# Waits between the first products of each stage removed, fillers of real operands, a reordered opening, and second layers of the picked experts alone

### What is the reference?

```python
h = _layernorm(x) * (1 + ca) + sa
x = x + ga * (attn @ w_o + lat @ w_lo)            # layer 0: q, k, v and lk, lv; rope; causal softmax
h = _layernorm(x) * (1 + cb) + sb
pre = jnp.einsum('bsd,edf->ebsf', h, w1) + b1[:, None, None, :]
act = jnp.stack([jnp.tanh(pre[0]), gelu(pre[1]), silu(pre[2])])
expert_out = jnp.einsum('ebsf,efd->ebsd', act, w2) + b2[:, None, None, :]
top_val, top_idx = jax.lax.top_k(gate_scores, 2)  # gate_scores: b, s, 3
for i in range(2):
    j = top_idx[:, 0, i]                          # the first token picks for the whole entry
    moe_out = moe_out + top_val[..., i:i + 1] * expert_out[j, batch_idx]
x = x + gb * moe_out
...
# layer 1: causal attention with 8 key heads and 32 query heads, then silu(x @ Wg.T) * (x @ Wu.T) @ Wd.T
```

### What does the change do?

All waits of TensorE behind single products at the stage beginnings go. Identity transposes ahead of and between the normalizations become matmuls of 512 columns with real operands, except in the opening. In the opening, three of the four `lv` value tiles are projected at step -1 and the fourth at step 0, the low halves of the first three rotated items are made by VectorE instead of GpSimd, and the exponential's first use is moved ahead by a one-column activation; at step 1, two groups of transposes come behind the projections. In the expert stage the first layers run in the order 0, 2, 1; expert 1 goes to the place of the expert not picked, held in a register read from a small integer tile; only the two picked second layers are multiplied, chosen by register. All three second layers are kept in SBUF, and the gate is multiplied into expert 1's on VectorE instead of GpSimd.

```diff
+def keep_loaded(pe, bank, left, right, times):
+    for _ in range(times):
+        pe.matmul(bank, left, right, start=True, stop=True, skip_group_check=True)
...
 # latent_attention
-            found += [("lv", 0, t) for t in (range(TB) if s == -1 else ())]
+            found += [("lv", 0, t) for t in {-1: range(TB - 1), 0: range(TB - 1, TB)}.get(s, ())]
...
-    first_values = [("lv", 0, t) for t in range(TB)]
+    first_values = [("lv", 0, t) for t in range(TB - 1)]
+    VALUE_BANK = (3, 0, 1)
+    first_ropes = [("q", 0, 0), ("k", 0, 0), ("lk", 0, 0)]
...
+                if s == -1:
+                    act.activation(exp_seed[:], ident[:, 0:1], ACT.Exp)
...
+            def first_low(item):
+                n = rope_place[item]
+                hi, lo = target(item)
+                dve.wait_ge(rope_hi, n)
+                dve.tensor_tensor(lo, turned[:, n % 2], hi.bitcast(F32), ALU.subtract).then_inc(first_rope_lo, 1)
...
                         if c == NC - 1:
                             last.then_inc(proj_done, 1)
-                            pe.wait_ge(proj_done, use[item])
-                        else:
-                            last.then_inc(eased, 1)
-                            pe.wait_ge(eased, len(first_items) * c + first_items.index(item) + 1)
...
-                transposes(s - 1, 1)
-                transposes(s - 1, 2)
+                if s != 1:
+                    transposes(s - 1, 1)
+                    transposes(s - 1, 2)
                 for item in items(s):
                     if item not in first_items:
                         project(item)
-            next_norm.rows_tensor(pe, lambda t: keep_busy(pe, ps_t[:, 0], ident, 8))
+                if s == 1:
+                    transposes(s - 1, 1)
+                    transposes(s - 1, 2)
+            last_unit = U - 1
+            next_norm.rows_tensor(pe, lambda t: keep_loaded(pe, ps_t[:, 0], oT.hi[:, last_unit % OS, 0:P],
+                                                            wo.hi[:, last_unit % WS, :], 4))
...
 # experts
+    SEQUENCE = (0, 2, 1)
+    SLOTS = 2
-        w1, w2 = sc.split("w1", [P, 2, NC, D]), sc.split("w2", [P, 2, FT, D])
+        w1, w2 = sc.split("w1", [P, 2, NC, D]), sc.split("w2", [P, E, FT, D])
-        outputs = [("b2", t) for t in range(TB)] + [(e, t) for e in range(E) for t in range(TB)]
+        outputs = ([("b2", 0), ("b2", 1), ("b2", 2), (0, 0), ("b2", 3)] + [(0, t) for t in range(1, TB)]
+                   + [(1, t) for t in range(TB)])
...
+                        if m == 2 * FT:
+                            act.wait_ge(slots_known, 1)
+                            slot = bass.ds(act.value_load(slots[0:1, 2:3], min_val=0, max_val=2), 1)
+                        to = aT.hi[:, place, f] if place < 2 else aT.hi[:, slot, f, :].rearrange("p a s -> p (a s)")
...
+                def gated_weights(n):
+                    dve.wait_ge(raw_in[n % RAW], 16 * (n // RAW + 1))
+                    dve.tensor_tensor(raw[:, n % RAW, :], raw[:, n % RAW, :], gate, ALU.mult).then_inc(w2_by_vector, 1)
...
-                        if m <= 5:
-                            pe.wait_ge(pre_done, m + 1)
...
-                                pe.wait_ge(pre_done, f + 1)
-                            else:
-                                last.then_inc(eased, 1)
-                                pe.wait_ge(eased, FIRST * c + f + 1)
...
+                def out(i, t, expert):
+                    pe.wait_ge(split_done, piece_n[i + 1, 1, NC - 1] + 1)
+                    pe.wait_ge(a_lo, E * FT)
+                    n = output_n[i, t]
+                    wait(pe, added, n - 2)
+                    for f in range(FT):
+                        w = [half.rearrange("p a d -> p (a d)") for half in w2[:, expert, f, :]]
+                        last = mm3(pe, ps_out[:, n % 3], aT[:, i, f, t * P:(t + 1) * P], w, f == 0, f == FT - 1)
+                    last.then_inc(out_done, 1)
...
-                keep_busy(pe, ps_out[:, 0], ident, 20)
+                pe.wait_ge(split_done, 1)
+                keep_loaded(pe, ps_out[:, 0], w1.hi[:, 0, 0, 0:P], w1.hi[:, 0, 0, :], 9)
                 pre_first()
...
+                pe.wait_ge(slots_known, 1)
+                experts_of = [bass.ds(pe.value_load(slots[0:1, i:i + 1], min_val=i, max_val=i + 1), 1) for i in range(SLOTS)]
...
 # own_attention
-                            pe.wait_ge(proj_done, n + 1)
-                        else:
-                            eased_to[0] += 1
-                            last.then_inc(eased, 1)
-                            pe.wait_ge(eased, eased_to[0])
...
-                keep_busy(pe, ps_acc[:], ident, 20)
+                pe.wait_ge(split_done, 1)
+                keep_loaded(pe, ps_acc[:], wk.hi[:, 0, 0, :], wk.hi[:, 0].rearrange("p c n -> p (c n)"), 9)
...
 # gated_mlp
-                norm.rows_tensor(pe, lambda t: keep_busy(pe, ps_y, ident, 14))
-                keep_busy(pe, ps_y, ident, 14)
+                norm.rows_tensor(pe, lambda t: keep_loaded(pe, ps_y[:], hT.hi[:, 0, 0:P], hT.hi[:, 0, :], 6))
+                keep_loaded(pe, ps_y[:], hT.hi[:, 0, 0:P], hT.hi[:, 0, :], 6)
...
-                    if n < 2 * NC:
-                        pe.wait_ge(used, n + 1)
```

More of the change, by code:

```diff
@@ L535, in _ @@
                         gated_weights(piece)
+                if s == -1:
+                    for piece in found:
+                        split_low(piece)
+                    found = []
                 for item in turning:
                     rotated(item)
-                meanwhile = 0 if len(turning) > 1 or s < 0 else 1
+                turning = [item for item in turning if item not in first_ropes]
+                meanwhile = 0 if len(turning) > 1 else 1
                 for piece in found[:meanwhile]:
@@ L660, in _ @@
                 pT_high(s - 1, 0)
-                first_plain = [item for item in items(s)[:2] if item[0] in ("v", "lv")] if s < 0 else []
+                first_plain = [item for item in items(s)[:3] if item[0] in ("v", "lv")] if s < 0 else []
                 for item in first_plain if s > FIRST_STEP else ():
@@ L703, in out_of_psum @@
                     dve.wait_ge(swap_done, 2 * n)
-                    wait(dve, rope_lo, n - 2)
+                    if n - 2 > len(first_ropes):
+                        dve.wait_ge(rope_lo, n - 2 - len(first_ropes))
+                    else:
+                        wait(dve, first_rope_lo, n - 2)
                     dve.tensor_tensor(turned[:, n % 2], bank, k["cos"][:], ALU.mult).then_inc(bank_free, 1)
@@ L870, in _ @@
                     out_of_psum(item)
+                if s == -1:
+                    first_low(first_ropes[2])
         @block.tensor
@@ L876, in ready @@
                 if is_rope(item):
-                    pe.wait_ge(rope_lo, rope_place[item])
+                    if item in first_ropes:
+                        pe.wait_ge(first_rope_lo, rope_place[item])
+                    else:
+                        pe.wait_ge(rope_lo, rope_place[item] - len(first_ropes))
                 else:
@@ L1057, in experts @@
         row, tops, r_max, beaten = sc.sb("row", [P, E]), sc.sb("tops", [P, 2, TB]), sc.sb("r_max", [P, TB]), sc.sb("beaten", [P, TB])
-        inverse_of, last_pick = sc.sb("inverse_of", [P, 1]), sc.sb("last_pick", [P, E])
+        inverse_of, unpicked, not_second = sc.sb("inverse_of", [P, 1]), sc.sb("unpicked", [P, E]), sc.sb("not_second", [P, E])
+        slot_weight = sc.sb("slot_weight", [P, TB, SLOTS])
+        slots = sc.sb("slots", [P, 3], mybir.dt.int32)
         weight = sc.sb("weight", [P, TB, 4])
@@ L1092, in pre_bank, with weight_target @@
             return ps_out[:, m] if m < FIRST else ps_pre[:, m % 3]
-        pieces = ([(e, 0, c) for e in (0, 1) for c in range(NC)] + [(0, 1, 0), (0, 1, 1)] + [(2, 0, c) for c in range(NC)]
-                  + [(0, 1, 2), (0, 1, 3)] + [(e, 1, c) for e in (1, 2) for c in range(NC)])
+        pieces = ([(e, 0, c) for e in SEQUENCE[:2] for c in range(NC)] + [(0, 1, c) for c in range(NC - 1)]
+                  + [(SEQUENCE[2], 0, c) for c in range(NC)] + [(0, 1, NC - 1)] + [(e, 1, c) for e in (1, 2) for c in range(NC)])
         piece_n = {piece: n for n, piece in enumerate(pieces)}
-        gated_order = [n for n, (e, m, c) in enumerate(pieces) if m]
-        SPLITS = [(6, 7), (8,), (9,), (10,), (11, 12), (13,), (14,), (15,), (16,), (17,), (18,), (19,)]
+        gated_order = [n for n, (e, m, c) in enumerate(pieces) if m and e != 1]
+        vector_gated = [piece_n[1, 1, c] for c in range(NC)]
+        SPLITS = [(6, 7), (8,), (9,), (10, 11), (12, 13), (14,), (15,), (16,), (17,), (18,), (19,), (20,)]
+        def weight_target(piece):
+            e, m, c = piece
+            hi, lo = (w2[:, e, c, :]) if m else w1[:, SEQUENCE.index(e) % 2, c, :]
+            return hi, lo
         with nc.Block() as block:
@@ L1143, in split_high @@
                     e, m, c = pieces[n]
-                    if e >= 2:
```

(86 more changed lines are left out.)

45 lines of the change are left out of this document (25 added, 20 removed).

### Where does the old version spend its time?

One profiled execution on the slowest core, in us unless ns is written; L12 is line 12 of the kernel. 1 busy time (PEld: TensorE's weight loads), 2 busy tenths in 40 slices (PEclk: granted clock), 3 DMA queues, 4 the chain that ended last, 5 costly groups with the idle time before them and its releaser, 6 DMA issues. The chain is left out here.

```text
span 1098.5 us, 17240 instructions; the slowest of 8 cores (1079.0 to 1098.5 us)
## 1 busy us (share of the span) xinstructions
PE 1046.8 (95%) x5318; PEld 869.8 (79%) x5318; DVE 664.2 (60%) x1660; ACT 740.2 (67%) x1680; POOL 650.3 (59%) x520
## 2 busy tenths in 40 slices
PE   6879999999999999999999999999899988999987
PEld 3658888888888888888888888887657857888866
DVE  5256656766775675676578466556654336454546
ACT  5488867876876886787688678667375247566464
POOL 3666856855773685485477477544367238757252
PEclk9989999999999999999999999999999988888888
DMA  8112313231231331313132112120142235645561
GB/s 250 45 29 73 98 53 87 60 94 54 78 106 43 111 88 53 89 52 111 39 92 68 44 54 67 49 68 1 46 133 68 58 87 164 158 119 143 130 195 55
DMA packets 77778, 93.69 MB, mean 85 GB/s; under 512 B 5908, under 2 KB 42644, under 8 KB 77688
## 3 DMA queue, kind: packets, MB, share of 16 engines
q1 hardware_dynamic: 77542, 92.51, 29.8%
q10 hardware_dynamic: 146, 0.07, 0.0%
HBM read 92.04 MB, written 0.26 MB: 84 GB/s over the span
## 5 line engine op out<-in xcount | busy, mean ns | idle before, releaser
L517 POOL TENSOR_TENSOR a_rope<-a_rope,a_sin 128x512 f32<-128x512 f32 x72 | 93.3, 1296 | 243.2 <-ACT a_rope L572 243.2
L591 ACT ACTIVATE a_prob<-a_prob,a_neg 128x384 f32<-128x384 f32 (+3 forms) x256 | 141.1, 553 | 32.0 <-DVE a_neg L759 31.0
L759 DVE CUSTOM_DVE_ANT_0 a_prob<-wide_ps_wide,a_mask 128x384 f32<-128x384 f32 (+3 forms) x256 | 115.6, 484 | 33.9 <-PE wide_ps_wide L66 30.3
L786 DVE TENSOR_TENSOR a_pT_lo<-a_ps_t,a_pT_hi 128x384 fp32r<-128x384 f32 (+1 forms) x192 | 110.9, 591 | 10.8 <-ACT a_pT_hi L600 8.5
L803 DVE SCALAR_TENSOR_TENSOR all_acc<-a_ps_x,a_inv,all_acc 128x512 f32<-128x512 f32 x116 | 86.8, 748 | 40.9 <-issue 39.2
L64 PE MATMUL a_ps_x<-a_wo_lo,a_oT_hi 128*128 128x512 f32 x256 | 108.6, 424 | 2.9 <-DVE all_x L803 2.1
L505 POOL TENSOR_TENSOR a_wo_lo<-wide_ring,a_wo_hi 128x512 fp32r<-128x512 f32 x65 | 84.6, 1302 | 30.2 <-ACT a_wo_hi L564 30.2
L520 POOL TENSOR_TENSOR a_rope<-a_rope 128x512 f32<-128x512 f32 x72 | 94.7, 1315 | 10.9 <-POOL a_rope L517 0.9
L66 PE MATMUL a_ps_x<-a_wo_hi,a_oT_hi 128*128 128x512 f32 x256 | 100.7, 393 | 0.0
L65 PE MATMUL a_ps_x<-a_wo_hi,a_oT_lo 128*128 128x512 f32 x256 | 100.3, 392 | 0.0
L975 PE MATMUL a_ps_t<-all_ident,a_prob 128*128 128x128 f32 x640 | 92.2, 274 | 8.5 <-DVE a_pT_lo L786 6.0
(11 more groups left out here) (396 smaller groups left out, 3160.4 us busy)
## 6 DMA issues: line engine op xcount, KB each, us to landing
wide_ring<-in_L_attn_w_q SPq DMA_DIRECT2D x64, 256.0 KB, 3.9
wide_ring<-in_L_attn_w_o SPq DMA_DIRECT2D x64, 256.0 KB, 2.8
all_x<-in_L_wmod SPq DMA_DIRECT2D x10, 1024.0 KB, 6.9
wide_ring<-in_L_attn_w_lv SPq DMA_DIRECT2D x32, 256.0 KB, 2.8
wide_ring<-in_L_attn_w_lo SPq DMA_DIRECT2D x32, 256.0 KB, 2.7
wide_ring<-in_L_ffn_w SPq DMA_DIRECT2D x24, 256.0 KB, 3.1
wide_ring<-in_L_attn_w_v SPq DMA_DIRECT2D x16, 256.0 KB, 3.3
wide_ring<-in_L_attn_w_k SPq DMA_DIRECT2D x16, 256.0 KB, 3.7
```

The costliest lines, as they stand in the source:

```text
L517: pool.tensor_tensor(swapped[:, n % 2], swapped[:, n % 2], k["sin"][:], ALU.mult).then_inc(sin_done, 1)
L591: act.activation(row, row, ACT.Exp, bias=neg[:, u % 2, i:i + 1], scale=-1.0, accum_out=total[:, u % 4, i:i + 1]).then_inc(exp_done, 1)
L759: dve.tensor_tensor_reduce(prob[:, u % 2, SCORE_AT[i]:SCORE_AT[i] + (i + 1) * P], ps_s[:, bank, at:at + (i + 1) * P], k["mask"][:, S - (i ...
L786: dve.tensor_tensor(pT.lo[:, part], ps_t[:, (3 * u + pc) % 2, 0:part.stop - part.start], pT.hi[:, part].bitcast(F32), ALU.subtract).then_i ...
```

### How long did it take before?

| | |
|---|---|
| median of 3 runs | 1104.28 us |
| profiled execution | 1100.23 us, span of its slowest core 1098.5 us |
| spans of the eight cores | 1079.0 to 1098.5 us |
| TensorE matmul | 1046.8 us busy, 95% |
| TensorE weight load | 869.8 us, 79% |
| VectorE | 664.2 us, 60% |
| ScalarE | 740.2 us, 67% |
| GpSimd | 650.3 us, 59% |
| DMA | 93.69 MB, 85 GB/s |

### What happened to the run time?

New time over old: 0.9697, so faster.

The kernel after took 1078.48 us (median of 10 runs, 1055.89 to 1166.65), against 1103.34 us before (median of 10, 1085.99 to 1131.37). That is 24.9 us or 2.3% less in the medians, and within what was forecast (1076 us, 1056 to 1098). Each ratio to the kernel before that is given here leaves out the slow runs, those over 1.5% above their kernel's fastest or with one half of the chip over 1% behind the other at a lower clock, and so it differs from the ratio of the medians. It is 0.9697 here, with a 95% interval of 0.9561 to 0.9833: faster, but the interval does not exclude a gain under 2%.

What follows compares the result with a forecast made beforehand. TensorE, busy 95% of the span, was taken to bound the kernel: 1104.3 - 17 (waits) - 11 (expert) + 4 (late operands) - 2 (opening) gave 1078 us, and 2 more for the clock gave 1076, between 1056 and 1098.

Steps and rivals of the forecast that it cites:

- TensorE bounds the kernel, so what leaves its queue counts in full: Whole kernel: TensorE is busy 95% of the span; work taken off its queue counts in full unless another engine is late.
- A wait costs 0.34 us, all of them 17 us: Stage beginnings: three matmuls take 1.02 us with the wait, 0.68 without; opening 5.4, experts about 5, second attention 4.1, MLP 2.7.
- The unpicked expert's 48 matmuls are worth 10.9 us: Expert stage: leaving out the unpicked expert's second layer removes 48 matmuls of 0.227 us, 10.9 us.
- Operands come too late, 2 us in the experts' outputs and 2 us in the opening: Losses: 2 us as the first output tile awaits second layers split on GpSimd, 2 for late projection operands in the opening.
- The reordered opening gives 1 to 2 us: Opening: the new order may give back 1 to 2 us of the idle time around 50 us.
- The fillers cost what the transposes cost: Fillers: the new ones were taken to cost the same as the transposes, so no time was counted.
- The clock adds 2 us of gain: All cores: real operands and shorter gaps may keep the clock up, gaining up to 19 us; 2 were counted.
- The rival: Stage beginnings: without waits, dense work brings one or two more long stretches at 0.81, 1097 to 1116 us; slower chance 0.09.

### Why was the prediction right in its time and direction, and where its terms were off?

The forecast was 1076 us, faster by over 2% at 0.58; 1078.48 us was measured, 2.3% under the median before, with an interval (0.9561 to 0.9833 of the time before) that leaves open whether the gain is over 2%. In what follows, undisturbed cores are those that no long stretch at a low clock slowed. The main cause is that TensorE no longer waits for its own products at the beginnings of the stages. With only these waits put back, the cores at an undisturbed clock went from 1053.3 to 1069.8 us; with only these waits taken from the kernel before, from 1083.1 to 1068.5 us. The second cause is that the unpicked expert's second layer is left out, 10.6 us.

- *TensorE bounds the kernel, so what leaves its queue counts in full: right.* It was busy 95% of the span and is 96% now.
- *A wait costs 0.34 us, all of them 17 us: right in the sum, 16.5 us.* The distribution missed at its end. The MLP's eight waits were put at 2.7 us, and its matmuls became only 0.9 us shorter, because the clock, 1.00 there before on undisturbed cores, fell to 0.81 some 6 us behind the MLP's beginning after. Where it stayed up, with only the waits taken from the kernel before, they gave about 2.7 us. The Trainium skill, in "TensorE: Matmul & The Clock Gate", section "Step-by-step: what each phase is for", says that one matmul's drain overlaps the next one's fill. By that rule a wait for the engine's own end exposes the drain, and the trace agrees that such a wait lengthens three matmuls, from 0.68 us to 1.02; how much of the 0.34 us is the drain, no run here shows.
- *The unpicked expert's 48 matmuls are worth 10.9 us: right.* With as many put back, 10.6 us were added on undisturbed cores: 11.4 us in the experts' stage, less 1.9 us in the MLP, whose clock stayed up in that kernel.
- *Operands come too late, 2 us in the experts' outputs and 2 us in the opening: too much.* No output waited for GpSimd's split of the second layers. The first one waited 0.9 us for VectorE, and the clock then stood at half for about 3 us. In the opening the loss depends on the order: taking the waits from the old order gave only 2.6 us of 5.4 in the first stage, as TensorE then waited 3.7 us instead of 2.7 for the value tiles and ran longer at half the clock behind that wait; with the new order putting them back cost the full 5.6.
- *The reordered opening gives 1 to 2 us: wrong, mis-sized.* With the old order in the kernel after, the first stage grew from 758.7 to 766.3 us, 7.7 between unrounded means, and undisturbed cores from 1053.3 to 1059.2 us over the runs. Only the gap at 50 us had been counted. The one of 3.9 us behind it, where TensorE waited for the first transposed probabilities, shrank too (the longest is 1.9 us now), and the clock between 40 and 80 us, which falls behind such gaps, was higher: on core 3, 0.92 and 0.99 in the two halves instead of 0.83 and 0.91.
- *The fillers cost what the transposes cost: wrong.* They cost 5.5 to 7 us. With identity transposes back, undisturbed cores took 1046.3 us instead of 1053.3. The filler of real operands waits 3.07 us for a low half on GpSimd ahead of the experts and 2.88 us ahead of the second attention, and then runs its nine matmuls in 3.78 and 4.21 us at half the clock. These two places and the MLP's normalization cost 5.2 us, and the MLP's lower clock 1.8. The term had been put at nothing without a reason. At full clock nine such matmuls would take 9 x 0.227, about 2.0 us, and the twenty transposes ahead of the experts took 2.37; what had not been asked is when the operand is there, and at which clock the filler then runs.
- *The clock adds 2 us of gain: wrong in sign.* Real operands did not hold the clock on all cores. In 13 of 14 runs of the kernel after a pair of cores had a mean clock under 0.965, and in the profiled executions of both kernels such pairs stood at 0.81 for 156 us and more. The medians lie 20 us over the undisturbed cores before and 25 us after. In the profiled executions of seven kernels a core with one such stretch took 8 to 18 us longer than the mean of the undisturbed ones (before: 1098.5 us against 1081.7).

The missed terms cancelled in part: about 6 us more from the opening and 3 us less lost to late operands, against 6 us lost to fillers and 7 us to the clock (2 gained were counted, 5 more were lost). That 1076 and 1078 lie so close is partly luck. The parts also don't add up exactly: put back one at a time they give 26 to 28 of the 29.8 us between undisturbed cores, and 2 to 4 us stay unassigned.

The rival, that the waits keep the clock up and their removal makes the kernel slower, was wrong in the outcome and perhaps not in its mechanism. On one chip, all 18 runs of three kernels without the waits (the third expert's work back, identity fillers, and the kernel before less its waits) had a pair of cores under a mean clock of 0.965; of 17 runs with them (the kernel before, and the waits put back), 11 had one. On a second chip it was 4 of 9 (the opening's old order, and identity fillers in the MLP alone) and 2 of 7 (the kernel before). In the profiled executions without waits the clock fell to 0.81 as early as 24 to 28 us in four of six, never so early in the two with them (76 and 84 us). So few runs, of kernels that differ in more than the waits, can't settle it, and the kernel before had the two slowest of those 17, 1169.76 and 1203.6 us. If it is so, it cost little: on one chip the median lay 20.8 us over the undisturbed cores in the kernel before and 21.0 us without its waits. With identity fillers in all stages 4 of 4 runs still had a fallen pair, so nothing here shows that the fillers' data decide it. The Trainium skill, in "TensorE: Matmul & The Clock Gate", section "Seeing it yourself", tells of a limiter that takes a whole die to 13/16 of the clock once three of its cores run dense matmuls, and holds it while the load lasts. 13/16 is the 0.81 of the traces; but here the clock fell on pairs of cores and rose again under the same load, in the first attention after 156 to 184 us, and the measurement decides.

### What carries over to other kernels?

On an engine that bounds the kernel, a wait for one's own product costs time at each place, 0.34 us here; count the waits, multiply by the difference between the row of a product with the wait and that of one without, and look in each stage whether a later operand then takes the gain. A filler must be ready before the gap it fills and shorter than it: an operand that is itself late turns the filler into the thing waited for. Where the clock differs between cores and runs, compare the cores of equal clock; here that showed each part to 1 or 2 us, while the medians differed by what the clock did. Parts that are measured one at a time need not add up: the opening's waits were worth 5.6 us in the new order and 2.6 in the old.

### What did the runs show of the hardware that was not expected?

The clock had a third level beside 1.2 and 2.4 GHz: 0.81 of full speed, on pairs of cores (0 and 1, 2 and 3, 4 and 5, 6 and 7) at the same time, while other pairs of the chip, with the same work, stayed at 1.00 apart from short falls behind gaps. In the first attention a stretch lasted 156 to 160 us in seven kernels (76 to 236 us, 28 to 184 and 80 to 236 in three of them) and then ended under unchanged load; only on cores 0 and 1 of the kernel before without its waits did one last from 28 to 212 us. It began within some 15 us of a dense stretch's beginning behind a gap, and a matmul of 512 columns then takes 0.263 us instead of 0.227.

In the profiled execution of the kernel after all eight cores were at 0.81 in the MLP. With the waits back, or with identity fillers in place of the real ones, none were; with the third expert's work back two were, with the old opening two (from the end of the second attention on), with neither waits nor real fillers (the kernel before without its waits) two. The kernel before, with its waits and identity transposes, had cores 0 and 1 fall in the MLP, and cores 6 and 7 were at 0.81 from before it. No single condition explains that.
